# A hybrid attention kernel: experts on two PSUM banks, one output copy a step, the query spread dealt out, scores on two banks

**Profile.** How to read it: one execution, slowest core, us unless ns; L and a number is a source line. 1 busy time by engine, 2 the same in 40 slices (tenths; PEclk the granted TensorE clock), 3 DMA queues, 4 the chain that set the end, 5 groups by cost and what they waited for, 6 DMA issues and landing times.

```text
span 2746.2 us, 72459 instructions
## 1 busy us (share of the span) xinstructions
PE 2225.5 (81%) x29102; PEld 1445.1 (53%) x29102; DVE 2050.8 (75%) x4164; ACT 1374.8 (50%) x3531; POOL 1314.7 (48%) x1850
## 2 busy tenths in 40 slices
PE   6778888888978888887897888888888788888775
PEld 3446555554644555555464555555455455555542
DVE  4877687858887777785997777776788777877553
ACT  3136665654235756555323676565523476556532
POOL 0026656652225656563322765665222566565532
PEclk9979999998987999999997999999999899989986
DMA  3365444310344443340136354333024454432100
GB/s 101 104 147 141 133 115 106 112 48 12 115 117 102 134 125 103 92 127 26 47 103 139 90 152 112 86 91 103 20 61 130 106 150 124 121 86 75 59 16 8
DMA packets 202826, 263.49 MB, mean 96 GB/s; under 512 B 86488, under 2 KB 154350, under 8 KB 200942
## 3 DMA queue, kind: packets, MB, share of 16 engines
q1 hardware_dynamic: 200174, 250.36, 33.8%
q10 hardware_dynamic: 2304, 8.39, 0.8%
HBM read 193.81 MB, written 57.58 MB: 92 GB/s over the span
## 4 chain that ended last, share of the span: by engine, by line
PE 41%; DVE 27%; ACT 15%; issue 8%; SPq 4%; DMA 2%; POOL 1%; ACTq 1%; PEld 0%; DVEq 0%; PEldq 0%; POOLq 0%
DVE arena L1572 7%; PE P L770 6%; PE P L905 6%; PE P L938 5%; PE P L923 3%; DVE arena L1601 3%; PE P L833 3%; PE P L852 3%; ACT arena L1163 3%; DVE arena L1614 2%; ACT late L1035 2%; DVE late L1491 2%; ACT arena L1184 2%; PE P L686 2%; DMA late<-attn_dram 2%
## 5 line engine op out<-in xcount | busy, mean ns | idle before, releaser
L650 POOL TENSOR_TENSOR arena<-arena 128x270 f32<-128x270 f32 x1024 | 722.5, 738 | 429.4 <-PE P L905 299.4
L528 POOL TENSOR_TENSOR late<-late 128x128 f32<-128x128 f32 (+1 forms) x512 | 327.6, 651 | 736.2 <-ACT late L1035 715.8
L1163 ACT ACTIVATE arena<-P 108x512 f32<-108x512 f32 x512 | 305.6, 597 | 594.2 <-PE P L905 590.1
L1614 DVE TENSOR_TENSOR arena<-P,arena 128x540 f32<-128x540 f32 x512 | 362.0, 714 | 227.9 <-PE P L938 225.4
L938 PE MATMUL P<-arena,qbd 128*128 128x432 f32 (+3 forms) x1024 | 452.0, 529 | 57.1 <-ACT qbd L1128 35.6
L905 PE MATMUL P<-ident,arena 128*108 128x128 f32 x2560 | 411.5, 288 | 86.2 <-ACT arena L1163 44.3
L905 PEld LDWEIGHTS P<-ident,arena 128*108 128x108 f32 x2560 | 314.9, 139 | 244.9 <-issue 144.4
L770 PE MATMUL P<-we_sb,late 128*128 128x512 f32 x512 | 303.7, 677 | 153.0 <-DVE late L1491 89.9
L1572 DVE SCALAR_TENSOR_TENSOR arena<-arena,dw_sb 128x1024 f32<-128x1024 f32 (+1 forms) x320 | 367.9, 1210 | 0.9
L1601 DVE TENSOR_REDUCE arena<-arena 128x108 f32<-128x1080 f32 x256 | 325.5, 1271 | 2.2
L923 PE MATMUL P<-arena 108*32 108x32 f32 x20480 | 296.8, 203 | 1.9 <-issue 1.8
(11 more groups left out here) (163 smaller groups left out, 3145.8 us busy)
## 6 DMA issues: line engine op xcount, KB each, us to landing
arena<-vd_dram SPq DMA_DIRECT2D x384, 198.0 KB
arena<-vd_dram SPq DMA_DIRECT2D x384, 99.0 KB
arena<-kd_dram SPq DMA_DIRECT2D x64, 181.0 KB, 5.1
arena<-kd_dram SPq DMA_DIRECT2D x64, 145.0 KB, 4.4
qd_dram<-arena SPq DMA_DIRECT2D x4, 2178.0 KB, 8.3
arena<-qd_dram SPq DMA_DIRECT2D x64, 132.0 KB, 4.4
arena<-in_x_dram SPq DMA_DIRECT2D x16, 512.0 KB, 6.9
offs_dram<-arena SPq DMA_DIRECT2D x64, 128.0 KB, 2.4
```

What stands on the lines that cost most here:

```text
L528: add = lambda out, other: nc.gpsimd.tensor_tensor(out, out, other, ALU.add)
L650: ins = nc.gpsimd.tensor_tensor(view(att[unit % 3][:, TAPS * xp:TAPS * xp + 1], [[KEYS, CHUNKS], [1, TAPS], [2 * TAPS, WR]]), view(hat[v % ...
L1163: A(keysT[unit % 2][0:KEYS, 0:512], PT[0:KEYS, :], ACT.Copy).then_inc(t_copied, 1)
L1614: V.tensor_tensor(prod[n // 2 % 2][:, 540 * (n % 2):540 * (n % 2) + 540], view(P[unit % 3][:, 0:1], [[WC + 2 * d, 3 * WR], [d, 3], [1, WC] ...
```

**Starting point.**

- median of 3 runs: 2754.48 us (2746.54 to 2761.62)
- the profiled execution's own time, and its span: 2747.75 us, 2746.2 us
- busy: TensorE matmuls, weight loads: 2225.5 us (81%), 1445.1 us (53%)
- busy: VectorE, ScalarE, GpSimd: 2050.8 us (75%), 1374.8 us (50%), 1314.7 us (48%)
- mean granted TensorE clock: 0.917
- expert matmuls (L770), 512 records: busy 303.7 us
- output copies (L1184), 768 instructions: busy 175.9 us
- query spread (L1128) in the 430 us from 880 to 1310, 52 instructions: busy 23.2 us

**Task.**

```python
# layer 0: sampled keys and values, per head group g
attn = softmax(einsum('bgnc,bgckn->bgnk', qf, ks_))
out = einsum('bgnk,bgckn->bgnc', attn, vs_)
x = x + out @ w_proj + b_proj
# layer 1
t = t + num / den                     # causal linear attention of _ln_t(t)
router_probs = softmax(x @ router_w + router_b)
top_p, top_i = top_k(router_probs, 2); top_p = top_p / sum(top_p)
expert_out = einsum('bnd,edc->bnec', x, expert_w) + expert_b
t = t + einsum('bnk,bnkc->bnc', top_p, take_along_axis(expert_out, top_i))
```

**Change tried.**

- Experts: the second matmul of a pair goes to bank `PY` and the first stays in `PZ`; each waits for the reader of the pair before it in its own bank, no longer for the other reader. The expert phases begin two slots later. What `PY` held of the router moves to `PX`, with waits of its own. The router weights are turned in one matmul instead of four, and the expert bias is one matmul against a block-diagonal matrix.
- Mixed outputs: all eight units of a step are written to one packed region of bank `PO`, and copied by one instruction a step instead of twelve. The last transpose of a unit goes to bank `P[2]`, and its copy to SBUF comes ahead of the second layer's slot on ScalarE.
- Scores: `P[2]` being taken, scores use two banks in turn; a score waits for the weighting of two units before, not three.
- The query spread is done a step earlier, one of its four instructions after each of the units 4 to 7; the second half of the hats (`hats_done`) moves from unit 0 to unit 1.

```diff
-OWN = (3, 3, 2)
+OWN = (8,)
...
                     if phase == 5:
                         pe.wait_ge(ln_ready, U + 1)
+                        if U:
+                            pe.wait_ge(logit_ready, U)
                         turned(PX, ln, lnT_ready)
...
                     if phase == 10:
                         pe.wait_ge(qk_ready, U + 1)
                         turned(PX, qk[:, 512:1024], kt_ready)
-                        if U:
-                            pe.wait_ge(logit_ready, U)
+                        done = U if u == 0 else U - 1
+                        if done > 0:
+                            pe.wait_ge(ex_scaled, 4 * done)
...
                     if phase == 18:
                         pe.wait_ge(ln2_ready, U + 1)
-                        turned(PY, ln2, ln2T_ready)
+                        if u < BANDS - 1:
+                            pe.wait_ge(dve_c1, (U + 1) * CHAIN_C1 + 1)
+                        turned(PX, ln2, ln2T_ready)
                     if phase == 19:
                         pe.wait_ge(ln2T_copied, U + 1)
                         for j in range(4):
-                            ins = mm(PY[:, E * j:E * j + E], q4(ln2T[U % 2], j), wr_sb[:, :], start=True, stop=True)
+                            ins = mm(PX[:, E * j:E * j + E], q4(ln2T[U % 2], j), wr_sb[:, :], start=True, stop=True)
                         ins.then_inc(route_ready, 1)
                     if phase == 25:
                         pe.wait_ge(gate_ready, U + 1)
                         if u < BANDS - 1:
                             pe.wait_ge(v_c, U + 2)
                         else:
-                            pe.wait_ge(ex_scaled, 4 * U)
                             pe.wait_ge(ex_used, 4 * U)
-                        for j in range(4):
-                            ins = mm(PZ[0:E, 128 * j:128 * j + 128], rw[:, E * j:E * j + E], ident[:, :], start=True, stop=True)
-                        ins.then_inc(gateT_ready, 1)
+                        mm(PZ[0:4 * E, 0:128], rw, ident[:, :], start=True, stop=True).then_inc(gateT_ready, 1)
                     if phase == 26:
                         pe.wait_ge(gateT_copied, U + 1)
-                        for j in range(4):
-                            ins = mm(q4(PZ, j), wT[:, 128 * j:128 * j + 128], be_sb[:, :], start=True, stop=True)
-                        ins.then_inc(bias_c, 1)
-                    if 28 <= phase < 36:
-                        k = phase - 28
-                        j, h = divmod(k, 2)
-                        if k == 0:
+                        mm(PZ[:, :], wT, be_sb[:, :], start=True, stop=True).then_inc(bias_c, 1)
+                    if 30 <= phase < 38:
+                        j, h = divmod(phase - 30, 2)
+                        if h:
+                            if j:
+                                pe.wait_ge(ex_scaled, 4 * U + j)
+                            elif u < BANDS - 1:
+                                pe.wait_ge(dve_c1, (U + 2) * CHAIN_C1)
+                        elif j:
+                            pe.wait_ge(ex_used, 4 * U + j)
+                        else:
                             pe.wait_ge(acc_ready, U + 1)
-                        elif h:
-                            pe.wait_ge(ex_used, 4 * U + j + 1)
-                        else:
-                            pe.wait_ge(ex_scaled, 4 * U + j)
-                        mm(PZ[:, :], q4(ln2T[U % 2], j), we_sb[:, 512 * h:512 * h + 512], start=True, stop=True).then_inc(ex_ready, 1)
+                        mm((PZ, PY)[h][:, :], q4(ln2T[U % 2], j), we_sb[:, 512 * h:512 * h + 512], start=True, stop=True).then_inc(ex_ready, 1)
...
-                        if k == 4 and unit >= 2 and OWN_AT[(unit - 1) % UNITS][2] == 0:
-                            pe.wait_ge(o_copied, b * (len(OWN) * STEPS) + groups_until(unit - 2))
-                        ins = nc.tensor.transpose((PT, PO)[k // 4][0:KEYS, 128 * (k % 4):128 * (k % 4) + 128],
+                        ins = nc.tensor.transpose((PT, P[2])[k // 4][0:KEYS, 128 * (k % 4):128 * (k % 4) + 128],
...
-                    at_unit = OWN_AT[n][2]
-                    if unit == ALL_UNITS - 1:
-                        pe.wait_ge(o_copied, b * (len(OWN) * STEPS) + groups_until(unit - 2))
+                    out = 128 + HC * OWN_AT[n][2]
+                    if unit and OWN_AT[n][2] == 0:
+                        pe.wait_ge(o_copied, b * (len(OWN) * STEPS) + groups_until(unit - 1))
                     pe.wait_ge(t_copied, b * (2 * ALL_UNITS) + 2 * unit + 2)
                     for k in range(CHUNKS):
-                        for h in range(STRIPS // PACK):
-                            at, p = HC * (4 * n + k) + VRUN * PACK * h, 32 * PACK * h
-                            out = 128 + 128 * at_unit + p
-                            ins = mm(PO[p:p + 32 * PACK, out:out + 32 * PACK],
-                                     keysT[unit % 2][0:KEYS, 128 * k + p:128 * k + p + 32 * PACK],
-                                     view(vt[v % 2][0:KEYS, at:at + 1], [[VRUN, PACK], [1, HC]]),
-                                     start=k == 0, stop=k == CHUNKS - 1)
+                        for j in range(STRIPS):
+                            at, p = VRUN * j + HC * (4 * n + k), PIX * j
+                            ins = mm(PO[p:p + PIX, out:out + HC], keysT[unit % 2][0:KEYS, 128 * k + p:128 * k + p + PIX],
+                                     vt[v % 2][0:KEYS, at:at + HC], start=k == 0, stop=k == CHUNKS - 1)
...
-                    if unit >= 3:
-                        pe.wait_ge(s_used, b * ALL_UNITS + unit - 2)
-                    mm(P[unit % 3][:, 0:3 * WR * (WC + 2 * d)], qbd[s % 2][:, 128 * n:128 * n + 128],
+                    if unit >= 2:
+                        pe.wait_ge(s_used, b * ALL_UNITS + unit - 1)
+                    mm(P[unit % 2][:, 0:3 * WR * (WC + 2 * d)], qbd[s % 2][:, 128 * n:128 * n + 128],
...
-                        turns_before = b * BANDS + max(2 * a - 1, 0)
+                        turns_before = b * BANDS + max(2 * a - 2, 0)
                         if turns_before:
-                            pe.wait_ge(logit_ready, turns_before)
+                            pe.wait_ge(ex_scaled, 4 * turns_before)
...
-                    if phase in (29, 31, 33, 35):
-                        j = (phase - 29) // 2
+                        A(wT, PZ[0:4 * E, 0:128], ACT.Copy).then_inc(gateT_copied, 1)
+                    if phase in (31, 33, 35, 37):
+                        j = (phase - 31) // 2
...
-                            ins = A(q4(late_ex[j % 2], e), q4(PZ, e), ACT.Copy, scale=rw[:, E * j + 4 + e:E * j + 5 + e])
+                            ins = A(q4(late_ex[j % 2], e), q4(PY, e), ACT.Copy, scale=rw[:, E * j + 4 + e:E * j + 5 + e])
...
+                def hats_done(h):
+
                     act.wait_ge(absd, b * STEPS + h + 1)
                     A(hat[h % 3], hat[h % 3], ACT.Relu, bias=1.0, scale=-1.0).then_inc(hat_ready, 1)
 
-                def spread_q(h):
+                def spread_q(h, j):
 
                     i, g = divmod(h, G)
-                    if g == 0:
+                    if g == 0 and j == 0:
                         act.wait_ge(qj_in, b * (64 * ROUNDS) + 64 * i + 64)
-                    if h >= 2:
+                    if h >= 2 and j == 0:
                         act.wait_ge(s_mm, b * ALL_UNITS + UNITS * (h - 1))
-                    for j in range(STRIPS):
-                        r = slice(32 * j, 32 * j + 32)
-                        ins = A(view(qbd[h % 2][r, PIX * j:PIX * j + 1], [[128, PATCHES], [PC, PR], [1, PC]]),
-                                view(qj[r, QROWS * g + 1:QROWS * g + 2], [[PC, PATCHES], [RP, PR], [1, PC]]),
-                                ACT.Copy, scale=SCALE)
-                    ins.then_inc(qbd_ready, 1)
+                    r = slice(32 * j, 32 * j + 32)
+                    ins = A(view(qbd[h % 2][r, PIX * j:PIX * j + 1], [[128, PATCHES], [PC, PR], [1, PC]]),
+                            view(qj[r, QROWS * g + 1:QROWS * g + 2], [[PC, PATCHES], [RP, PR], [1, PC]]),
+                            ACT.Copy, scale=SCALE)
+                    if j == STRIPS - 1:
+                        ins.then_inc(qbd_ready, 1)
...
-                    if unit:
-                        act.wait_ge(o_ready, b * ALL_UNITS + unit)
-                    A(keysT[unit % 2][0:KEYS, 512:640], PO[0:KEYS, 0:128], ACT.Copy).then_inc(t_copied, 1)
+                    A(keysT[unit % 2][0:KEYS, 512:640], P[2][0:KEYS, 0:128], ACT.Copy).then_inc(t_copied, 1)
...
-                    for j in range(STRIPS):
-                        r = slice(32 * j, 32 * j + 32)
-                        out_at, in_at = 128 * first + HC * g, at + HC * j
-                        ins = A(view(otok[r, out_at:out_at + 1], [[128, many], [1, HC]]),
-                                view(PO[r, in_at:in_at + 1], [[128, many], [1, HC]]), ACT.Copy)
-                    ins.then_inc(o_copied, 1)
+                    at = 128 * first + HC * g
```

(70 more changed lines are left out.)

**Forecast.** The prediction took TensorE, in program order, to bound the kernel. Savings of 75 (experts), 30 (query spread) and 18 us (output copies), less 30 us for two score banks, took 2754.5 to 2661 us; forecast 2660, range 2585 to 2745 us.

**Outcome.** New time over old: 0.9198, so faster.

The kernel took 2536.72 us (median of 4 runs, 2522.08 to 2544.78) against 2758.05 us before: a ratio of 0.9198, 95% interval 0.9146 to 0.925, so 221 us less. The profiled execution took 2538.30 us, its span is 2536.7 us.

A forecast was written before the change was run, and what follows sets the result against it.

The forecast's parts named there:

- the sum: Over TensorE's idle time: 75 + 30 + 18 - 30, about 93 us saved from 2754.5 us, giving 2661 us.
- What bounds it: TensorE, taking slots in program order, bounds the kernel where the change acts; it is busy 81% of the span.
- Experts, 75 us: Ahead of expert matmuls, all eight in one bank: half of TensorE's 153.0 us idle time saved, about 75 us.
- Output copies, 18 us: Ahead of transposes: of 22.8 us waiting for output copies, about 18 us saved.
- Query spread, 30 us: Ahead of scores: 35.6 us of waiting for the query spread should go nearly whole, about 30 us saved.
- Two score banks, 30 us lost: At the scores: without the third bank, one unit less of lead adds an estimated 30 us; two banks often suffice.
- The way to a slower kernel: 512 score matmuls each wait 0.35 us more behind VectorE's second-layer bursts: 180 us added, 2811 us; slower by over 0.5%: 0.12.

**Why the prediction was wrong: the direction was right, the gain more than twice as large.**

The time forecast was 2660 us, 93 us less; it came to 2536.72 us, 221 us less, and below the range. The main cause of the gain is that TensorE, which works in program order, no longer stands so long behind ScalarE and the experts' readers: its idle time ahead of expert matmuls went from 153.0 to 34.6 us, ahead of transposes from 86.2 to 10.0 us. Both parts of the change carry it. The second expert bank, with the merged gate and bias matmuls, put into the old kernel alone, saved 113 us; the attention's part alone saved 76 us; together they saved 221 us. On top of the experts' part, the query spread with the split hats saved 45 us, and the rest of the attention's part 63 us: fewer output copies, the last transpose's own bank and the early place of its copy, less what the two score banks cost. Some 10 us of the 63 belong to two attention turns that the kernel with the experts' part alone did in one slot (idle time ahead of them 15.6 us there, 5.1 us in the changed kernel).

The step that failed is the sum. It added up single waits that the old profile names, as if each were worth the same whatever else changes, and it held nothing for TensorE's busy time. The runs showed two terms much too small, one cost too large, 102 us of busy time gone, and some 32 us, with about 20 either way, that come only when both parts are there.

- *What bounds it.* That TensorE in program order bounds the kernel was right: with its waits gone, 118 us ahead of expert matmuls and 76 us ahead of transposes, the time fell.
- *Experts, 75 us.* The prediction took half of the 153.0 us of idle time ahead of expert matmuls. They gave 113 us. That only part of the removed idle time would be saved was right: with the experts' part alone TensorE's idle time fell by just 38 us (520.7 to 482.6), and 22 us came back ahead of transposes, behind ScalarE. What the sum did not hold is TensorE's busy time, which fell by 58 us in the same kernel (2225.5 to 2167.5). The merged gate and bias matmuls, which were in the change and not in the sum, account for 23 us of it (78.0 to 54.6, the sum of their groups' busy times); put back in fours into the changed kernel they cost 19 us.
- *Output copies, 18 us.* The prediction took most of the 22.8 us that transposes waited for output copies. With twelve copies a step put back the kernel took 2590.38 us, 49 us more, of which an estimated 12 us are not theirs, since that kernel also did two attention turns in one slot (idle time ahead of them 17.6 us instead of 5.1). That leaves some 37 us, with about 16 either way, twice the term. A wait of the old profile was not what it is worth once another is gone: with the experts' part alone in the old kernel, the waits for output copies rose from 22.8 to 42.7 us (8.9 us of it two waits in which ScalarE itself stood behind VectorE). And when the copies' part was added, the waits for the copy of transposes fell too, from 47.8 to 26.8 us. That output copies queued ahead had caused these is what ScalarE's timeline suggests; the bank and the place of the last copy changed with them, so it is not shown.
- *Query spread, 30 us.* The prediction took most of the 35.6 us that scores waited for it. It gave 45 us, with about 17 either way: put back in one go the scores waited 33.0 us for it, and the transposes 26.8 us for ScalarE, 24 us more than in the changed kernel; in return the scores' wait for VectorE was 45.4 us instead of 66.8 us.
- *Two score banks, 30 us lost.* Alone in the old kernel they cost 9 us (ratio 1.0034). The prediction had VectorE mostly waiting for scores; it waits in 221 of 512 weightings, 225.4 us in all. The other way round it read 24.3 us, which are the waits of the scores' weight loads (the score matmuls' own were 16.9 us). The 30 us come from no row, and no run shows them. The way to a slower kernel, 180 us lost at this place, did not come. What two banks cost in the changed kernel stays open.
- *Adding the terms.* Put alone into the old kernel, the experts' part saved 113 us and the attention's part 76 us, 189 us in sum; together they saved 221 us. Alone, each leaves part of TensorE's wait to the other. With the experts' part alone the idle time ahead of transposes rose from 86.2 to 108.1 us; with the attention's part alone that ahead of expert matmuls rose from 153.0 to 161.7 us.

Of the difference of the two spans, 209.5 us, 107 us are idle time and 102 us busy time of TensorE, and a sum by idle time alone cannot see the second half. The busy time fell by 31 us in the transposes, 23 us in gate and bias, 19 us in the experts, 13 us in the scores, and 16 us in the first two projections of a turn (86.3 to 70.1). Beside the gate and bias matmuls these are the same instructions in the same number. Two reasons can be seen in the traces. Groups are torn less often: by TensorE's timeline some 80 of the 512 groups of five transposes stood in two pieces before and four after, an estimated 15 us of the 31 (0.60 + 0.30 us against 0.71 us). And the clock is up for more of the time. The mean granted clock of 0.917 and 0.931, between levels of 0.5 and 1, puts an estimated 456 us and 350 us of the spans at the low level, 1.2 GHz (twice the part missing to 1, times 2746.2 us and 2536.7 us). This came with the experts' part: with it alone the clock was 0.927 to 0.934 in four executions, with the attention's part alone 0.910 to 0.919, in the old kernel 0.911 to 0.923. How much of the 102 us each reason is worth was not tried.

**What to carry to other kernels.**

Where one engine works through everything in program order, a wait that the profile names after one instruction can be caused by those queued ahead of it on the other engine: look at the whole idle time ahead of the waiting group, and at the other engine's timeline for what stands in front. A wait that is small now can grow when another is removed (the 22.8 us behind output copies became 42.7 us here), so it is no measure of what its removal is worth in a change of several parts. Removing stalls can also shorten busy time (fewer torn groups, a clock that stays up; here 79 of 209.5 us, the merged matmuls not counted), so a sum of idle times alone can be far too small. Two such bottlenecks on one in-order engine can cover for each other, so that removing both gives more than the two alone (221 us against 113 and 76 here).

**What was not expected of the hardware.**

The last eight expert matmuls run with nothing beside them but their own readers, before and after. Before, each of them took 2.09 us in two records, with waits of 1.2 to 1.3 us for the reader between them, and the clock never rose. After, TensorE's timeline has them in one piece:

```profile
2516.45 2.07 PE L759 MATMUL P<-be_sb,late 32*128 32x512 f32 x2 [0.36 <-ACT late L1021]
2519.36 11.04 PE L771 MATMUL P<-we_sb,late 128*128 128x512 f32 x16 [0.84 <-DVE late L1472]
```

The windows over the eight, before and then after (us, busy PE, PEld, DVE, ACT, POOL, granted clock, DMA share, GB/s):

```profile
2714.40:2739.90 25.50, 16.59 (x16) 4.02 (x16) 4.51 (x16) 3.43 (x12) 6.14 (x12) 0.50 0.00 0
```

```profile
2519.30:2530.50 11.20, 10.70 (x16) 3.18 (x16) 4.51 (x17) 3.44 (x12) 5.23 (x10) 0.79 0.00 1
```

The prediction gave two of these matmuls about 4.2 us with two banks; they took 11.04 / 4 = 2.76 us. Part of that is that they follow each other without a gap: two such matmuls in one piece at a granted clock of 0.50 took 3.76 us (at 2508.60 us). The rest is the clock: at 1.2 GHz all through before (0.50), it rose to 2.4 GHz during the run of matmuls without gaps (0.79 on average). The Trainium skill, "TensorE: Matmul & The Clock Gate", section "A second HAM failure mode: psum-queue depth-cycling", describes a kernel whose short idles between groups of matmuls, while it cycles through PSUM banks, made the clock go up and down. The trace agrees in part: the same eight matmuls with the same readers ran at 0.79 without the waits, but with them the clock stayed at 0.50 and did not go up and down. The seven waits, 8.9 us in all, thus cost more than themselves: 25.5 us became 11.2.
